# Residual jobs on both sides of the experts, with loads, counts and row scaling moved, in the merged first stage of a two-layer kernel

**Profiler page.** The page is one execution under the profiler, slowest core; times in us unless marked ns, Lnnn a source line. Parts: engine busy times, 40 slices in busy tenths (PEclk is TensorE's granted clock), DMA queues, the critical chain, the costliest instruction groups (busy, mean ns, idle before and its releaser), DMA issues. The chain is left out here.

```text
span 1868.3 us, 38884 instructions
## 1 busy us (share of the span) xinstructions
PE 1651.1 (88%) x11942; PEld 916.9 (49%) x12100; DVE 1517.9 (81%) x3070; ACT 1139.3 (61%) x1721; POOL 1387.0 (74%) x796
## 2 busy tenths in 40 slices
PE   5589776965499999999999999999999999799888
PEld 4255433522255555555555555555555555356566
DVE  8557766899588988899898889889888988689831
ACT  6334333432678778777877778787777877312133
POOL 7563323487599999999999999999999999555411
PEclk9789888988799999999999999999999999889989
DMA  6333455566798988988989989989989988300001
GB/s 191 102 90 107 143 156 162 160 190 183 189 181 177 230 186 179 223 186 188 217 187 193 215 180 198 216 176 200 213 181 200 211 185 158 95 1 1 0 6 40
DMA packets 732913, 294.08 MB, mean 157 GB/s; under 512 B 629088, under 2 KB 696674, under 8 KB 732848
## 3 DMA queue, kind: packets, MB, share of 16 engines
q1 hardware_dynamic: 730816, 290.33, 68.9%
q0 software_dynamic: 2048, 3.15, 0.8%
HBM read 101.34 MB, written 58.85 MB: 86 GB/s over the span
## 5 line engine op out<-in xcount | busy, mean ns | idle before, releaser
L1222 POOL TENSOR_TENSOR probs_lo<-probs 128x1024 bf16<-128x1024 f32 x512 | 953.7, 1894 | 88.8 <-ACT probs L1190 88.2
L1190 ACT ACTIVATE probs<-scores,neg_max 128x1024 f32<-128x1024 f32 x512 | 588.3, 1149 | 224.4 <-DVE neg_max L1109 215.7
L1109 DVE CUSTOM_DVE_ANT_0 scores<-score_ps,bias_tab 128x1024 f32<-128x1024 f32 x512 | 620.4, 1220 | 85.3 <-issue 78.2
L1039 PEld LDWEIGHTS turn_ps<-ident_bf,probs 128*128 128x128 bf16 x4096 | 261.1, 98 | 146.0 <-issue 55.9
L1023 PE MATMUL score_ps<-x 128*128 128x512 bf16 x866 | 273.6, 383 | 55.1 <-DMA x<-qk_parts 24.4
L1039 PE MATMUL turn_ps<-ident_bf,probs 128*128 128x128 bf16 x4096 | 313.8, 219 | 0.2
L425 POOL TENSOR_TENSOR qk_parts<-rotated,qk_parts 128x1024 bf16<-128x1024 f32 x64 | 136.4, 2132 | 173.4 <-ACT qk_parts L840 172.7
L1058 PE MATMUL pv_ps<-probs_t_hi,v_hi_lo 128*128 128x512 bf16 x1024 | 263.6, 380 | 0.3 <-DVE share L1141 0.3
L1197 ACT COPY probs_t_hi<-turn_ps 128x1024 bf16<-128x1024 bf16 x256 | 253.8, 991 | 0.0
L1124 DVE COPY probs_t_hi<-turn_ps 128x1024 bf16<-128x1024 bf16 x256 | 172.7, 674 | 0.8 <-PE turn_ps L1039 0.8
L698 PE MATMUL turn_or_qk_ps<-xn_t,wqk 128*128 128x512 f32 x256 | 136.9, 662 | 36.0 <-DVE rotated L572 34.5
(11 more groups left out here) (216 smaller groups left out, 2378.3 us busy)
## 6 DMA issues: line engine op xcount, KB each, us to landing
x<-qk_parts SPq DMA_DIRECT2D x192, 256.0 KB, 3.3
qk_parts<-qk_parts SPq DMA_DIRECT2D x256, 128.0 KB
v_hi_lo<-v_parts SPq DMA_DIRECT2D x64, 256.0 KB, 3.0
bias_tab<-bias_by_distance SPq DMA_DIRECT2D x64, 240.0 KB, 3.7
v_parts<-bias_tab SPq DMA_DIRECT2D x52, 256.0 KB, 2.1
probs_t_lo<-probs_lo SPq DMA_TRANSPOSE x512, 3.1
g<-in_x SPq DMA_DIRECT2D x4, 512.0 KB, 5.7
dispatch<-dispatched SPq DMA_DIRECT2D x8, 256.0 KB, 3.9
```

Of the source, the lines that this page charges most:

```text
L1039: mm = pe.transpose(tp[n % 2][:, k, :], PRB[n % NP][:, k * P:k * P + P], ident16[:])
L1109: v.tensor_tensor_reduce(SB[n % 2][:], sp_[n % 2][:], TB[s][:, j:j + S], -SCALE, 3.0e38, ALU.add, ALU.min, neg_max[:, n % 16:n % 16 + 1]). ...
L1190: act.activation(PR[n % NP][:], SB[n % 2][:], ACT.Exp, bias=neg_max[:, m:m + 1], scale=-1.0, accum_out=row_sum[:, m:m + 1]).then_inc(exped, 1)
L1222: g.tensor_tensor(LQ[n % NL][:], PR[n % NP][:], PRB[n % NP], ALU.subtract).then_inc(low_made, 1)
```

**Old kernel.**

- Median of 3 runs (lowest to highest): 1863.34 us (1861.14 to 1864.14)
- The profiled execution's own time; its span: 1870.0 us; 1868.3 us
- Granted TensorE clock, mean: 0.956
- Busy share: TensorE, its weight loads, VectorE, ScalarE, GpSimd: 88%, 49%, 81%, 61%, 74%
- First rotation starts: 72.26 us
- Last unit's last rotation operation starts: 465.98 us
- First score product of attention: 484.82 us
- 80 to 90 us: busy TensorE, VectorE, ScalarE, GpSimd: 8.73, 3.56, 1.37, 7.57 of 10
- 270 to 300 us: the same: 18.27, 16.02, 7.91, 6.68 of 30
- 430 to 440 us: the same: 8.15, 9.72, 4.53, 7.75 of 10
- 450 to 460 us: the same: 6.17, 9.76, 2.31, 8.11 of 10

**Computes.**

```python
xn = _layernorm(x)
qkv = xn @ qkv_w.T                        # 16 heads of 64; q and k are rotated (rope)
kb = -p * log1p(a * abs(pos_q - pos_k))   # bias by distance, one p and one a a head
attn = softmax(q @ k.T * SCALE + kb); s = (attn @ v) @ out_w.T

attn_out = layer_norm(xn, attn_nw, attn_nb)               # 4096 rows
combine, dispatch = top1_gate(attn_out, wg, capacity=512)  # 8 experts
h = gelu(dispatched @ inter_w + inter_b)                  # 512 rows an expert
expert_out = h @ output_w + output_b
moe_out = combine * expert_out
res = gelu(attn_out @ res_inter_w + res_inter_b) @ res_output_w + res_output_b
coef = softmax(attn_out @ res_coef)
f = res * coef[:, :1] + moe_out * coef[:, 1:] + xn
```

**Modification.** The order of jobs becomes four residual jobs, eight experts, four residual jobs, with new slots for the experts' start and end (10 and 40) and new shares of the v steps (18 before the experts, 8 among them, 26 behind). The counts come first among the steps. Half of the angle work moves to VectorE's beginning, the output weights' load and split to slots 10 to 15. An expert's rows are loaded when the rows three experts before have been turned. The distances are made by two iotas and finished by ScalarE in slot 14. The residual bias is multiplied and added on GpSimd, ahead of the last four residual jobs. Gathered rows are scaled by ScalarE, and VectorE adds them eight tiles at a time. Tables and first score operands of attention are loaded in slot 63, ahead of the last three writes.

```diff
-M_SLOTS, E_SLOTS = 11, 44
-V_EARLY, V_AMID = 6, 30
+M_FIRST, W_SLOTS, E_SLOTS = 4, 10, 40
+V_FIRST, V_MID = 18, 8
...
-    steps, base = [], [("h", 0, i) for i in range(3)] + [("n", 0, 0), ("h", 0, 3)]
+    base = [("n", 0, 0)] + [("h", 0, i) for i in range(FT)]
...
+    marks = [4, base.index(("t", 0, 0)), base.index(("o", job_of_expert(E - 1), FT - 1)), len(base) - 1]
+    values = [0, V_FIRST, V_FIRST + V_MID, 2 * NW]
...
-    knots = [(0, 3), (1, 7), (M_SLOTS, early), (E_SLOTS, mid), (UNITS - 3, len(steps))]
+    knots = [(0, 0), (1, 4), (W_SLOTS, ends[1]), (E_SLOTS, ends[2]), (UNITS - 3, len(steps))]
...
-    XNT, COS, SIN, MOE = K.XNT, K.COS, K.SIN, K.X
+    XNT, COS, SIN, MOE = K.XNT, K.COS, K.SIN, K.SACC
...
-    SCAT_FIRST, SCAT_EACH = 16, 4
-    ROWS_SLOT, GATHER_FROM, GATHER_EACH = 7, E_SLOTS + 1, 2
-    CLEAR_AT, DIST_AT, LN_AT, F_AT = 8, E_SLOTS - 1, E_SLOTS + 2, E_SLOTS + 4
+    SCAT_FIRST, SCAT_EACH = 8, 4
+    DIST_AT, BIAS_AT = W_SLOTS, W_SLOTS + 8
+    GATHER_FROM, GATHER_EACH = E_SLOTS, 2
+    LOAD_SLOT = UNITS - 1
+    MIX_AT = [GATHER_FROM + (b + 1) * BT // GATHER_EACH + 5 for b in range(B)]
...
 # SyncE
-            sp.dma_start(WO, io["wo2"].rearrange("h p m -> p h m")).then_inc(wo_in, DMA)
...
+                elif kind == "t":
+                    sp.wait_ge(dt_ready, k + 1)
+                    if k + RING < E:
+                        load_rows(sp, K, k + RING)
...
-                        load_rows(sp, K, e + RING)
...
-                if n == ROWS_SLOT:
+                if n == W_SLOTS:
                     sp.wait_ge(scat, DMA * NT)
                     for e in range(RING):
                         load_rows(sp, K, e)
+                    sp.dma_start(WO, io["wo2"].rearrange("h p m -> p h m")).then_inc(wo_in, DMA)
+                if 3 <= n < UNITS + 2:
+                    write_unit(n - 3)
...
+                if n == LOAD_SLOT:
+                    for s in range(6):
+                        sp.wait_ge(vb_wr[s], DMA * len(range(s, 2 * NW, 6)))
+                    for s in range(2):
+                        for k in range(4):
+                            load_table(sp, K, 0, s, k)
+                    for r in range(QR):
+                        sp.wait_ge(qk_wr[r], 4 * DMA * len(range(r, UNITS // 4, QR)))
+                    sp.wait_ge(h_ready, FT * NJOB)
+                    for s in range(2):
+                        load_scores_in(sp, K, 0, s)
+            write_unit(UNITS - 1)
...
-            sp.wait_ge(mixed, B)
-            for s in range(2):
-                load_scores_in(sp, K, 0, s)
...
 # GpSimd
+            def bias_rows_step(k):
...
+                if k % 2 == 0:
+                    g.tensor_tensor(bias_rows, mid_axis(b2r[:], BT), last_axis(K.coef_res[:, n], D), ALU.mult).then_inc(bias_added, 1)
+                else:
+                    g.tensor_tensor(K.G0[:, n, :], K.G0[:, n, :], bias_rows, ALU.add).then_inc(bias_added, 1)
...
+                if n == DIST_AT + 3:
+                    g.wait_ge(wo_in, DMA)
+                    g.tensor_copy(K.WB[:, 0, :, :], WO).then_inc(wb_made, 1)
+                if n == DIST_AT + 5:
+                    g.wait_ge(wb_made, 1)
+                    g.tensor_tensor(K.WB[:, 1, :, :], WO, K.WB[:, 0, :, :], ALU.subtract).then_inc(wb_made, 1)
+                if n >= BIAS_AT and n < BIAS_AT + 2 * B:
+                    bias_rows_step(n - BIAS_AT)
...
+                if n == UNITS - 2 and GATHERED:
+                    g.wait_ge(mixed, B)
+                    g.memset(K.SACC[:], 0.0)
...
 # VectorE
+            turns_of_angle()
             stats(0)
...
-                    ch.link(v.tensor_tensor(op4, op4, mid_axis(b2r[:], CT), ALU.add))
...
-                for t in range(b * BT, b * BT + BT):
-                    ins = v.scalar_tensor_tensor(out=K.G0[:, t, :], in0=MOE[:, t, :], scalar=K.coef_moe[:, t:t + 1],
-                                                 in1=K.G0[:, t, :], op0=ALU.mult, op1=ALU.add)
-                ins.then_inc(mixed, 1)
+                v.wait_ge(moe_scaled, b + 1)
+                v.tensor_tensor(K.G0[:, n, :], K.G0[:, n, :], MOE[:, n, :], ALU.add).then_inc(mixed, 1)
...
 # TensorE
-            for t in V_REST:
-                v_rows(t)
...
+                if n == 1:
+                    for t in V_REST:
+                        v_rows(t)
...
 # ScalarE
                 if i == 0:
-                    if k == 0:
-                        act.wait_ge(wb_made, 2)
...
+            def scale_rows(b):
+                act.wait_ge(gath[b], DMA * BT)
+                for t in range(b * BT, b * BT + BT):
+                    ins = act.activation(MOE[:, t, :], MOE[:, t, :], ACT.Identity, scale=K.coef_moe[:, t:t + 1])
+                ins.then_inc(moe_scaled, 1)
...
+                    act.activation(dist, dist, ACT.Identity, scale=bp[:, 0:1]).then_inc(f_ready, 1)
+                for b in range(B):
+                    if n == MIX_AT[b] - 1:
+                        scale_rows(b)
```

More of the change, by code:

```diff
@@ L104, in __init__, with expert_of, residual_of, job_of_expert @@
         self.var, self.rstd = sb(name + "_var", [P, NT]), sb(name + "_rstd", [P, NT])
+def expert_of(k):
+    e = k - M_FIRST
+    return e if 0 <= e < E else None
+def residual_of(k):
+    return k if k < M_FIRST else k - E
+def job_of_expert(e):
+    return M_FIRST + e
 def order_of_steps():
-    steps, base = [], [("h", 0, i) for i in range(3)] + [("n", 0, 0), ("h", 0, 3)]
+    base = [("n", 0, 0)] + [("h", 0, i) for i in range(FT)]
     for k in range(NJOB):
-        if NR <= k + 2 < NJOB:
-            base.append(("t", k + 2 - NR, 0))
+        if k + 2 < NJOB and expert_of(k + 2) is not None:
+            base.append(("t", expert_of(k + 2), 0))
         for i in range(FT):
@@ L116, in order_of_steps @@
             base.append(("o", k, i))
-    u, first, last = 0, base.index(("t", 0, 0)) - 12, base.index(("t", 1, 0))
+    marks = [4, base.index(("t", 0, 0)), base.index(("o", job_of_expert(E - 1), FT - 1)), len(base) - 1]
+    values = [0, V_FIRST, V_FIRST + V_MID, 2 * NW]
+    steps, ends, u = [], [], 0
     for at, step in enumerate(base):
         steps.append(step)
[L120 to L123, removed]
+        due = 0
+        for m0, m1, v0, v1 in zip(marks, marks[1:], values, values[1:]):
+            if m0 < at <= m1:
+                due = v0 + (v1 - v0) * (at - m0) // (m1 - m0)
         while u < due:
@@ L126, in order_of_steps @@
             u += 1
[L127 to L131, removed]
-    knots = [(0, 3), (1, 7), (M_SLOTS, early), (E_SLOTS, mid), (UNITS - 3, len(steps))]
+        if at in marks:
+            ends.append(len(steps))
+    knots = [(0, 0), (1, 4), (W_SLOTS, ends[1]), (E_SLOTS, ends[2]), (UNITS - 3, len(steps))]
     plan, done = [], 0
@@ L176, in before_heads @@
     bp_in, dist_made, ln_arg, ln_out = sem("bp_in"), sem("dist_made"), sem("ln_arg"), sem("ln_out")
+    bias_added, moe_scaled, consts_made = sem("bias_added"), sem("moe_scaled"), sem("consts_made")
     f_ready, f_wr, wo_in, wb_made = sem("f_ready"), sem("f_wr"), sem("aw_in"), sem("wb_made")
@@ L221, in before_heads @@
           for u in range(6)]
-    WO = hT[0][:].rearrange("p i c -> p (i c)").rearrange("p (h m) -> p h m", m=P)
-    dist = hT[0][0:H].rearrange("p i c -> p (i c)")
+    WO, bias_rows = K.SACC[:, BT * 2:, :], K.SACC[:, 0:BT, :]
+    dist = K.SACC[0:H, 0:FLEN // D, :].rearrange("p t d -> p (t d)")
     pos, ang, tn = [rq[i][:].rearrange("p a c -> p (a c)") for i in range(3)]
@@ L260, in before_heads @@
     V_REST = range(len(turns) - 3, NV)
-    SCAT_FIRST, SCAT_EACH = 16, 4
-    ROWS_SLOT, GATHER_FROM, GATHER_EACH = 7, E_SLOTS + 1, 2
-    CLEAR_AT, DIST_AT, LN_AT, F_AT = 8, E_SLOTS - 1, E_SLOTS + 2, E_SLOTS + 4
-    MIXED = (UNITS - 1 - GATHER_FROM - 4) * GATHER_EACH // BT
+    SCAT_FIRST, SCAT_EACH = 8, 4
[3 more added lines that the diff above has]
+    MIX_AT = [GATHER_FROM + (b + 1) * BT // GATHER_EACH + 5 for b in range(B)]
+    GATHERED = MIX_AT[-1] < UNITS - 2
     with nc.Block() as block:
@@ L281, in _ @@
                              io["x"][b].rearrange("(t p) d -> p t d", p=P)).then_inc(x_in[b], DMA)
+            for i in range(P // (DH // 2)):
+                sp.dma_start(freq[32 * i:32 * i + 32, :], io["freqs"].rearrange("(p o) -> p o", o=1)).then_inc(fr_in, DMA)
             sp.dma_start(gbc[:], io["attn_nw"].partition_broadcast(P)).then_inc(par_in, DMA)
             sp.dma_start(bbc[:], io["attn_nb"].partition_broadcast(P)).then_inc(par_in, DMA)
-            for i in range(P // (DH // 2)):
-                sp.dma_start(freq[32 * i:32 * i + 32, :], io["freqs"].rearrange("(p o) -> p o", o=1)).then_inc(fr_in, DMA)
             sp.dma_start(K.wv[:], io["wv"]).then_inc(K.wv_in, DMA)
@@ L307, in _ @@
                 load_expert(sp, K, io, e)
-            for g4 in range(1, 4):
-                load_halves(g4)
+            load_halves(1)
             def write_unit(n):
@@ L326, in after_step @@
```

(129 more changed lines are left out.)

**Predicted.** Four waits were taken to bound the merged stage at different times: 9 + 6 + 10 + 8 + 9 = 42 us, less 2 for a table load and GpSimd work, gives 40 us and 1823 us, range 1804 to 1843.

**After the run.** The changed kernel takes 1786.59 us in the median of 4 runs (1783.57 to 1794.93), the kernel before 1862.24 us (1861.09 to 1864.14, 4 runs). The ratio is 0.96, with a 95% interval of 0.9563 to 0.9637. The forecast was 1823 us in a range of 1804 to 1843: the direction was right, the gain of 75.7 us is 1.9 times the 40 us that were forecast.

What follows compares the result with a forecast made beforehand.

Steps and rivals of the forecast that it cites:

- TensorE is nearly full around this: Middle of the merged stage: earlier row requests remove most of TensorE's 35.1 us wait, but only 10 us count.
- The start: Start of the merged stage: counts first, output weights behind the scatters, angles' first half moved earlier; 9 us gained.
- into the wait for x: VectorE at the start: the angles' first half is done while it waits for x, part of the 9 us.
- The head: GpSimd before the first low part: 8 rows' scatters instead of 16, 0.98 us each, free first units sooner; 6 us.
- The tail: VectorE, over 97% busy: mixing, distances and bias free 18 us; 4.5 us of take-outs return, TensorE is busier; net 8 us.
- The turn: Turn to attention: first score operands go out before the last three writes, shortening the first score product's wait; 9 us.
- the wait ends with the Silus: Turn to attention: the operand wait ends some 6 us behind the last rotation instead of 17; counted as 9 us.
- The other side: Experts wait in ScalarE's and TensorE's fixed order, GpSimd bias rows delay low parts; costing 45 us gives 1868; slower 0.04.

Runs made afterwards that it cites:

- two other versions of that kernel: Kernel before with rows asked for at the turning, 1814.07 us; kernel before with a unit's writes ahead of the slot's steps, 1861.74 us.

**Why the forecast of 40 us was met by 76.**

**The cause.** The gain is mostly one edit: an expert's rows are asked for when the rows three experts before have been turned, and not when that expert's output has been taken. Put alone into the kernel before, it took 51 us away (1865.2 to 1814.07 us); taken alone out of the changed kernel, it gave 43 us back (1786.6 to 1829.67 us; 38 us when each is set against the kernel before in its own rounds). The forecast had 10 us for it.

**The failed step.** It was the sentence that TensorE's 35.1 us of waiting for dispatched rows would mostly go, "but TensorE is nearly full around this", so that 10 us were counted. TensorE was not full. From slot 12 to 44 (a slot makes one unit of q or k; there are 64) it was busy for 154.91 of 194 us, VectorE for 140.38, and the forecast had such a window before it (18.27 and 16.02 of 30 us between 270 and 300 us). So nothing in this stretch absorbed the wait. The price of one wait was not its own 7 us either but that of the slot: the next unit's products stood behind the turning in TensorE's fixed order, so five slots took 11.9 to 14.6 us, where with the early request they took 4.3 to 4.9, 42.6 us in all. The wait was also read as one number of 35.1 us; per slot it would have shown five slots of 8 us excess. The Trainium skill, Perfetto Trace Analysis, section Roofline, calls a kernel whose matmul and memory use are both low bound by latency, by stalls and dependencies. The measures of this stretch are others, a busy time of 80% for TensorE and 54% for the DMA engines, and they are not low, only short of full; what agrees with the page is that moving one dependency gave the gain.

**The start, 9 us forecast, 4.3 measured in one pair of traces.** The wait of 7.90 us for the counts went, and the angles' three operations fell from 9.28 to 6.38 us. But the step by which the angles' first half goes "into the wait for x" failed: it made that wait longer. VectorE now begins with it, and its input, the frequencies, lands only at 10.99 us, behind four loads of x. The first line of VectorE's timeline before; then, of after, its waits in the first 24 us and its timeline:

```profile
4.66 1.65 DVE L461 BATCH_NORM_STATS2 ln_six<-g 128x6 f32<-128x128 f32 x8 [4.66 <-DMA g<-in_x]
```

```profile
DVE rotated L532 <- DMA freq<-in_freqs: 11.0, 1, 11.0
```

```profile
11.78 0.69 DVE L533 TENSOR_SCALAR rotated<-rotated 128x1024 f32<-128x1024 f32 x1
12.50 0.69 DVE L534 TENSOR_SCALAR rotated<-rotated 128x1024 f32<-128x1024 f32 x1
13.23 1.64 DVE L505 BATCH_NORM_STATS2 ln_six<-g 128x6 f32<-128x128 f32 x8
```

The statistics begin 8.57 us later (13.23 against 4.66), of which 2.2 us are the three operations that only moved there. An estimate from these numbers: 7.90 + 2.90 won, less 8.57 - 2.24 lost, leaves 4.5, near the 4.3 measured. Whether putting the statistics first again would give the loss back was not tried.

**The head, 6 us forecast for the scatters, 28.6 between slots 0 and 12.** Part of that lies in the single execution that was profiled before: two other versions of that kernel took 93.8 and 95.8 us there instead of 101.9, against 73.3 after the change. In the profiled execution TensorE stood there once for 8.94 us, for nothing that the profile shows, and in those two it did not. Of the other 20 us the changed kernel loses 7.0 with the jobs in the old order, and 3.2 with 16 scatters in front of the first low part, where the forecast had 6 for the scatters and no term for the order. What is left, some 10 us, no run took apart. The traces show one wait that went with it: in the kernel before with the early request alone TensorE waited 11.7 us for VectorE to take residual jobs out of PSUM (the take-outs), 8.2 of them once, and in the changed kernel with the jobs in the old order 2.7 us.

**The tail, net 8 us forecast, 1.2 us lost.** VectorE was full there before and after (94.01 of 97 us after), so what it was given and spared is what counts, and the sum of this failed in three terms. First, the 5.6 us of adding the residual bias were counted as leaving the tail, and they had never stood in it: all eight additions ran between 95.8 and 190.8 us, and the tail began at 370. Of the kernel before, the line's starts, then groups of VectorE between 370 and 468 us:

```profile
L578 DVE TENSOR_TENSOR out_ps<-out_ps,b_res_rows x8: 689/694/699, 95.8 to 190.8; 128x512 f32<-128x512 f32 x8
```

```profile
L608 DVE SCALAR_TENSOR_TENSOR g<-x,coef_moe,g 128x128 f32<-128x128 f32 x27 | 9.9, 432 | 0.0
L601 DVE SCALAR_TENSOR_TENSOR hidden_t<-hidden_t 16x2048 f32<-16x2048 f32 x1 | 2.7, 2675 | 0.0
L624 DVE TENSOR_SCALAR hidden_t<-hidden_t,bias_p 16x2048 f32<-16x2048 f32 x1 | 2.4, 2425 | 0.0
```

Of the mixing's 12.3 us, 9.9 stood in it. Second, the four wide additions that replace the mixing took 8.3 us and not about 5. Third, more v tiles came in: 23 instead of 18, 15.5 instead of 12.2 us. The take-outs' 4.5 us were right. Groups of VectorE in the changed kernel between 293.5 and 391 us:

```profile
L641 DVE TENSOR_TENSOR bias_tab<-step_ps,bias_tab 128x512 bf16<-128x512 f32 x23 | 15.5, 682 | 0.0
L629 DVE SCALAR_TENSOR_TENSOR g<-out_ps,coef_res,g 128x128 f32<-128x128 f32 x16 | 4.5, 343 | 0.0
```

So the mixing's 9.9 and the distances' 5.1 us went, 15.0 us, and 8.3 + 4.5 + 3.3 = 16.1 us came in, which is the loss, to within a microsecond. With the jobs in the old order and the rest as changed, the tail took 85.6 us and not 96.0: only three of the wide additions stood in it, at 1.2 us each. Moving the jobs cost the tail 11.6 us (97.2 against 85.6). With what it gained elsewhere set against this, the order of the jobs made no difference in the total that the runs can tell: 1788.49 against 1786.59 us.

**The turn, 9 us forecast, 6.9 measured.** Right in kind: with the loads behind the last writes again the stretch took 19.6 us and not 11.9. The forecast's own figures, 6 us instead of 17, differ by 11 and not by the 9 that it counted. The step that failed is that the wait ends with the Silus. They were done at 398.16 us: the DMA queue, delayed by 14 loads, had 12 writes of the last three units to issue until 400.67 us, and the block ends with it; the first score product came at 402.57. The Trainium skill, DMA: Bandwidth & Descriptors, section Rules for kernel authors, says that spreading DMAs over the issuing engines gains no bandwidth and saves only issue time. Here 12 issues took 7.09 us; no run moved any of them to another engine.

**The other side.** The way to a slower time, experts held in the fixed order of ScalarE and TensorE and low parts held by the bias on GpSimd, did not show: from slot 12 to 44 the changed kernel took 149.7 us, and the kernel before with the early request alone, without either of them, took 148.6.

**What to carry to other kernels.**

Before a wait is discounted because the engine is busy, look at the busy time of all engines in that stretch: if all of them have slack, as here with the fullest at 80%, nothing may absorb the wait, and it can count in full, together with what stands behind it in the engine's fixed order. Count the stretch slot by slot; here five slots three times as long as their neighbours pointed at the cause, and the sum of their excess, 42.6 us, was most of the price. Look also where in time an operation runs before its removal is counted as a gain of a stretch. In a ring of buffers, ask for the next load at the buffer's last read, as here, and not at the end of the job that it belonged to.

**What the runs showed of the hardware beyond the forecast.**

The stalls went with a lower clock. With five waits for rows in it, the stretch of slots 12 to 44 ran at a granted TensorE clock of 0.90 (before) and 0.89 (changed, rows late); without them at 0.98 and 0.99. In the window where TensorE took up work again after the 6.41 us of waiting the granted clock was 0.74, between its levels of 1.2 and 2.4 GHz, and a matmul of a unit's product, 662 ns in the mean over the whole stage before, took 604 ns after. TensorE's busy time in the stretch fell with it, 154.91 to 144.88 us for nearly the same number of matmuls (562 and 561), in the kernel that differs by the early request alone.

Wide additions of the same shape differed. The four mixing additions of 128 x 1024, all operands in SBUF, took 1217 to 3037 ns on VectorE, 2070 in the mean, where the rotation's additions of that size, with one operand in PSUM, took 1224 to 1226 ns each. The forecast had about 5 us for the four, and they took 8.3. The traces show what stood beside them. Three of the four, of 2.51, 3.04 and 1.52 us, ran while GpSimd subtracted for a low part; the one of 1.22 us began 0.11 us before such a subtraction ended. With the jobs in the old order all four took 1215 to 1226 ns, beside gathers, an idle GpSimd or at most 0.49 us of a low part. From the timeline of the changed kernel:

```profile
318.34 2.13 POOL L440 TENSOR_TENSOR qk_parts<-rotated,qk_parts 128x1024 bf16<-128x1024 f32 x1
319.05 2.51 DVE L648 TENSOR_TENSOR g<-g,s 128x1024 f32<-128x1024 f32 x1
```

Here the two overlap by 1.42 us, and the addition took 1.29 us more than the shortest. No run separated the two, so this stays what the traces suggest.
